# Splitting the layer-norm apply over ScalarE and VectorE, with a deeper mask look-ahead, in a two-layer kernel

**Profile.** How to read it: one execution, slowest core, us unless ns; L and a number is a source line. 1 busy time by engine, 2 the same in 40 slices (tenths; PEclk the granted TensorE clock), 3 DMA queues, 4 the chain that set the end, 5 groups by cost and what they waited for, 6 DMA issues and landing times.

```text
span 3184.0 us, 49197 instructions; the slowest of 8 cores (3152.9 to 3184.0 us)
## 1 busy us (share of the span) xinstructions
PE 2417.5 (76%) x21109; PEld 1953.5 (61%) x21109; DVE 894.4 (28%) x1573; ACT 403.5 (13%) x417; POOL 90.6 (3%) x158
## 2 busy tenths in 40 slices
PE   1375756566675888888629999779999479969993
PEld 1254545445563776776428888658888368857883
DVE  1635344444433111111122222332222222231221
ACT  0011010101123122122220000110000210020002
POOL 2000000000000000000000000000000000000000
PEclk9587868777787999999859999889999789989996
DMA  9766565747240645646572233203233565423443
GB/s 104 123 147 120 121 128 113 144 102 155 58 105 11 150 110 129 141 108 135 162 185 83 83 110 83 83 12 99 83 107 86 162 178 145 137 82 103 142 126 119
DMA packets 264256, 364.00 MB, mean 114 GB/s; under 512 B 38626, under 2 KB 173794, under 8 KB 249570
## 3 DMA queue, kind: packets, MB, share of 16 engines
q1 hardware_dynamic: 204602, 207.66, 22.9%
q0 software_dynamic: 50224, 119.63, 22.7%
q10 hardware_dynamic: 9216, 33.56, 2.7%
HBM read 377.69 MB, written 102.76 MB: 151 GB/s over the span
## 4 chain that ended last, share of the span: by engine, by line
PE 70%; ACT 9%; DMA 8%; DVE 6%; issue 5%; POOL 0%; ACTq 0%; DVEq 0%; SPq 0%; POOLq 0%
PE pmm L476 60%; ACT wtb L442 6%; DMA out<-outstg 4%; PE pmm L471 3%; DVE wstg L408 2%; PE pT L601 2%; DMA xnat<-xin 2%; DVE bs2t L344 2%; ACT xnat L707 2%; PE pT L429 2%; ACT outstg L689 1%; DMA mstg<-mask 1%; PE pH L845 1%; PE pmm L485 1%; DMA wstg<-w 1%
## 5 line engine op out<-in xcount | busy, mean ns | idle before, releaser
L476 PE MATMUL pmm<-wtb,x1t 128*128 128x256 bf16 x16384 | 1931.9, 278 | 0.0
L476 PEld LDWEIGHTS pmm<-wtb,x1t 128*128 128x128 bf16 x16384 | 1588.0, 99 | 264.1 <-issue 2.7
L496 DVE SCALAR_TENSOR_TENSOR xnat<-pmm,xnat 128x256 bf16<-128x256 f32 x512 | 217.4, 425 | 1752.5 <-PE pmm L485 906.9
L442 ACT ACTIVATE wtb<-pT 128x1024 bf16<-128x1024 bf16 x256 | 247.8, 1022 | 1198.0 <-PE pT L429 1196.9
L429 PE MATMUL pT<-ident,wstg 128*128 128x128 bf16 x2048 | 182.5, 249 | 263.5 <-DVE wstg L408 193.9
L429 PEld LDWEIGHTS pT<-ident,wstg 128*128 128x128 bf16 x2048 | 148.0, 112 | 297.1 <-issue 292.8
L601 PE MATMUL pT<-ident,xnat 128*128 128x128 bf16 x1024 | 115.9, 302 | 191.0 <-DMA xnat<-xin 154.5
L500 DVE BATCH_NORM_STATS2 bnbt<-xnat 128x6 f32<-128x256 bf16 x512 | 218.7, 427 | 53.1 <-DVE xnat L496 0.5
L601 PEld LDWEIGHTS pT<-ident,xnat 128*128 128x128 bf16 x1024 | 99.3, 138 | 207.5 <-issue 205.1
L471 PE MATMUL pmm<-wtb,ones 1*128 1x256 bf16 x512 | 143.2, 280 | 53.0 <-ACT wtb L442 50.8
L654 ACT ACTIVATE stdt<-vpe 128x1 f32<-128x1 f32 x32 | 6.5, 203 | 1336.5 <-DVE vpe L647 1336.5
(11 more groups left out here) (54 smaller groups left out, 335.5 us busy)
## 6 DMA issues: line engine op xcount, KB each, us to landing
wts<-wtb SPq DMA_DIRECT2D x32, 2112.0 KB, 16.0
mstg<-mask POOLq DMA_DIRECT2D x32, 1024.0 KB, 10.0
wstg<-w POOLq DMA_DIRECT2D x32, 1024.0 KB, 10.0
wstg<-wb POOLq DMA_DIRECT2D x32, 1024.0 KB, 9.5
out<-outstg ACTq DMA_DIRECT2D x64, 512.0 KB, 3.4
xnat<-xin POOLq DMA_DIRECT2D x16, 1024.0 KB, 11.1
wstg<-am POOLq DMA_DIRECT2D x1, 1024.0 KB, 10.8
wstg<-bm POOLq DMA_DIRECT2D x8, 128.0 KB, 10.1
```

Source lines behind the costliest of these rows:

```text
L442: sC.inc(sc.activation(wtb[slw][:, :].rearrange("p (kt n) -> p kt n", n=NCW) [:, gp * 8:(gp + 1) * 8, sub * 128:sub * 128 + 128], pT[kk][: ...
L476: mm = t.matmul(pmm[bk][:, 0:NCW], x1t[:, kt * maxchunk + i * 128: kt * maxchunk + (i + 1) * 128], wtb[sl][:, kt * NCW:(kt + 1) * NCW], st ...
L496: sV.inc(v.scalar_tensor_tensor(sl_ap, pmm[bk][:, 0:NCW], 1.0, sl_ap, ALU.mult, ALU.add))
```

**Timings so far.**

| what | value |
|---|---|
| time, median of 2 runs | 3420.53 us (3418.66 to 3422.41) |
| the profiled execution's own time | 3185.51 us |
| its span on the slowest core | 3184.0 us |
| TensorE matmul, busy | 2417.5 us (76%) |
| VectorE, busy | 894.4 us (28%) |
| ScalarE, busy | 403.5 us (13%) |
| chain of waits: main matmuls (L476) | 60% of the span |
| chain of waits: output stores landing | 4% |
| chain of waits: in-place normalisation (L707) | 2% |
| chain of waits: output normalisation (L689) | 1% |

**Task.**

```python
bm = mask.reshape(Nb, 32, Kb, 32).sum(axis=(1, 3)) > 0
w  = (weight.reshape(Nb, 32, Kb, 32) * bm[:, None, :, None]).reshape(N, K)
x  = layernorm(x + x @ w.T + bias)

probs = softmax(x @ Wr.T)                 # 8 experts
topk_p, topk_i = top_k(probs, 2)          # normalised to a sum of 1, scattered into w
h    = einsum('ti,eri->ter', x, A)        # rank 16
lora = einsum('ter,te,eor->to', h, w, Bm) * 2
x    = layernorm(x + x @ Wb.T + bias + lora)
```

**Change tried.** Three things are changed. Each normalised tile is split: after layer 0 ScalarE takes columns 0 to 2047 and VectorE columns 2048 to 4095; in the output ScalarE takes quarters 0 and 2, and VectorE quarters 1 and 3, whose stores go out on SyncE's queue. The mask is loaded and reduced in halves of 2048 columns through four buffers of half the size. The mask pipe is run two tiles further ahead of the weights (tiles 0 to 7 loaded, 0 to 5 finished, before the first weight block).

```diff
-        mstg = [sbuf("mstg0", [128, D], BF16), sbuf("mstg1", [128, D], BF16)]
+        mstg = [sbuf(f"mstg{i}", [128, D // 2], BF16) for i in range(4)]
...
         def maskpipe_a(ntt):
...
+            for hf in range(2):
+                sl = (ntt * 2 + hf) % 4
...
+                    sV.inc(v.tensor_reduce(
+                        bs2t[s4][:, hf * 64:(hf + 1) * 64].unsqueeze(2),
+                        mstg[sl][:, :].rearrange("p (kb j) -> p kb j", j=32),
+                        AX, ALU.add))
...
                 maskpipe_b(2)
+                maskpipe_a(6)
                 maskpipe_b(3)
+                maskpipe_a(7)
+                maskpipe_b(4)
+                maskpipe_b(5)
...
-                        for ntt in (nci * 2 + 4, nci * 2 + 5):
+                        for ntt in (nci * 2 + 6, nci * 2 + 7):
                             if ntt < KT:
                                 maskpipe_b(ntt)
-                        for ntt in (nci * 2 + 6, nci * 2 + 7):
+                        for ntt in (nci * 2 + 8, nci * 2 + 9):
                             if ntt < KT:
                                 maskpipe_a(ntt)
...
+                    if qt % 2 == 0:
...
+                    else:
+                        @block.vector
+                        def _(v, i=i, pd=pd, qt=qt, ob=ob, of=of):
+                            if qt == 1:
+                                v.wait_ge(sV.h, pd)
+                            if of is not None:
+                                v.wait_ge(of[0].h, of[1])
+                            sV.inc(v.tensor_scalar(
+                                ob[:, :],
+                                xnat[:, i * D + qt * 1024:
+                                     i * D + (qt + 1) * 1024],
+                                rstdt[:, i:i + 1], nmbt[:, i:i + 1],
+                                ALU.mult, ALU.add))
...
+                        @block.sync
+                        def _(sy, i=i, qt=qt, ob=ob, vv=vv):
+                            sy.wait_ge(sV.h, vv)
+                            hres[0] = hdma(
+                                sy,
+                                write_out[t0 + i * 128:t0 + (i + 1) * 128,
+                                          qt * 1024:(qt + 1) * 1024],
+                                ob[:, :])
...
                     sC.inc(sc.activation(
-                        xnat[:, i * D:(i + 1) * D],
-                        xnat[:, i * D:(i + 1) * D],
+                        xnat[:, i * D:i * D + 2048],
+                        xnat[:, i * D:i * D + 2048],
                         AF.Identity, bias=nmbt[:, i:i + 1],
                         scale=rstdt[:, i:i + 1]))
...
+                @block.vector
+                def _(v, i=i, pd=pd):
+                    v.wait_ge(sV.h, pd)
+                    sV.inc(v.tensor_scalar(
+                        xnat[:, i * D + 2048:i * D + 4096],
+                        xnat[:, i * D + 2048:i * D + 4096],
+                        rstdt[:, i:i + 1], nmbt[:, i:i + 1],
+                        ALU.mult, ALU.add))
+                return [(sC, sC.n), (sV, sV.n)]
...
                     def _(g, i=i, apw=tuple(apw), nt0=t0s[c + 1]):
-                        g.wait_ge(sC.h, apv)
+                        for ss, vv in apw:
+                            g.wait_ge(ss.h, vv)
                         in_g[0] = gdma(
```

More of the change, by code:

```diff
@@ L179, in build_program @@
             "wstg_free": [None, None],
-            "mstg_free": [0, 0],
+            "mstg_free": [0, 0, 0, 0],
             "maskpipe_free": [0, 0],
@@ L326, in maskpipe_a, with _ @@
         def maskpipe_a(ntt):
-            sl = ntt % 2
             s4 = ntt % 4
[L329 to L348, removed]
+            for hf in range(2):
+                sl = (ntt * 2 + hf) % 4
+                gres = [None]
+                @block.gpsimd
+                def _(g, ntt=ntt, hf=hf, sl=sl):
+                    if state["mstg_free"][sl]:
+                        g.wait_ge(sV.h, state["mstg_free"][sl])
+                    gres[0] = gdma(
+                        g, mstg[sl][:, :],
+                        mask[ntt * 128:(ntt + 1) * 128,
+                             hf * (D // 2):(hf + 1) * (D // 2)])
+                gs, gv = gres[0]
+                @block.vector
+                def _(v, hf=hf, sl=sl, s4=s4, gs=gs, gv=gv,
+                      bf2=(bs2_free[s4] if hf == 0 else None)):
+                    v.wait_ge(gs.h, gv)
+                    if bf2 is not None:
+                        v.wait_ge(bf2[0].h, bf2[1])
+                    sV.inc(v.tensor_reduce(
+                        bs2t[s4][:, hf * 64:(hf + 1) * 64].unsqueeze(2),
+                        mstg[sl][:, :].rearrange("p (kb j) -> p kb j", j=32),
+                        AX, ALU.add))
+                state["mstg_free"][sl] = sV.n
             red_ready[ntt] = sV.n
@@ L668, in ln_prep, with ln_apply @@
             state["prep_done"][i] = sV.n
-        def ln_apply(i, write_out=None, t0=0, extra=None):
+        def ln_apply(i, write_out=None, t0=0):
             pd = state["prep_done"][i]
@@ L674, in ln_apply @@
                 for qt in range(4):
-                    slo = state.setdefault("outslot", [0])
-                    k = slo[0] % 2
-                    slo[0] += 1
+                    k = qt % 2
                     ob = outstg[k]
                     of = ofree[k]
[L681 to L698, removed]
@@ L699, in ln_apply, with _ @@
-                    ofree[k] = (sSs[(gidx2[0] - 1) % NS],
-                                sSs[(gidx2[0] - 1) % NS].n)
+                    if qt % 2 == 0:
+                        @block.scalar
+                        def _(sc, i=i, pd=pd, qt=qt, ob=ob, of=of):
+                            if qt == 0:
+                                sc.wait_ge(sV.h, pd)
+                            if of is not None:
+                                sc.wait_ge(of[0].h, of[1])
+                            sC.inc(sc.activation(
+                                ob[:, :],
+                                xnat[:, i * D + qt * 1024:
+                                     i * D + (qt + 1) * 1024],
+                                AF.Identity, bias=nmbt[:, i:i + 1],
+                                scale=rstdt[:, i:i + 1]))
+                            sc.wait_ge(sC.h, sC.n)
+                            sdma(sc,
+                                 write_out[t0 + i * 128:t0 + (i + 1) * 128,
+                                           qt * 1024:(qt + 1) * 1024],
+                                 ob[:, :])
+                        ofree[k] = (sSs[(gidx2[0] - 1) % NS],
+                                    sSs[(gidx2[0] - 1) % NS].n)
+                    else:
[3 more added lines that the diff above has]
+                                v.wait_ge(sV.h, pd)
+                            if of is not None:
+                                v.wait_ge(of[0].h, of[1])
+                            sV.inc(v.tensor_scalar(
+                                ob[:, :],
+                                xnat[:, i * D + qt * 1024:
+                                     i * D + (qt + 1) * 1024],
+                                rstdt[:, i:i + 1], nmbt[:, i:i + 1],
+                                ALU.mult, ALU.add))
+                        vv = sV.n
+                        hres = [None]
+                        @block.sync
[3 more added lines that the diff above has]
+                                sy,
+                                write_out[t0 + i * 128:t0 + (i + 1) * 128,
+                                          qt * 1024:(qt + 1) * 1024],
+                                ob[:, :])
+                        ofree[k] = hres[0]
@@ L701, in ln_apply, with _ @@
+                return [(sC, sC.n), (sV, sV.n)]
             else:
                 @block.scalar
-                def _(sc, i=i, pd=pd, extra=extra):
+                def _(sc, i=i, pd=pd):
                     sc.wait_ge(sV.h, pd)
-                    if extra is not None:
-                        sc.wait_ge(extra[0].h, extra[1])
                     sC.inc(sc.activation(
-                        xnat[:, i * D:(i + 1) * D],
-                        xnat[:, i * D:(i + 1) * D],
+                        xnat[:, i * D:i * D + 2048],
+                        xnat[:, i * D:i * D + 2048],
@@ L710, in _ @@
                         AF.Identity, bias=nmbt[:, i:i + 1],
                         scale=rstdt[:, i:i + 1]))
-            return sC.n
+                @block.vector
+                def _(v, i=i, pd=pd):
[5 more added lines that the diff above has]
+                        ALU.mult, ALU.add))
@@ L804, in build_program @@
             for i in range(nt):
-                apv = ln_apply(i)
-                x2t_i = transpose_tile(i, [(sC, apv)])
+                apw = ln_apply(i)
+                x2t_i = transpose_tile(i, apw)
                 router_tile(i, i % 2, x2t_i)
@@ L871, in build_program @@
             for i in range(nt):
-                apv = ln_apply(i, write_out=out, t0=t0)
```

(6 more changed lines are left out.)

**After the run.** The kernel now needs 1.6% more time.

| kernel | time, median (lowest to highest), runs | ratio to the kernel before, 95% interval |
|---|---|---|
| before | 3216.60 us (3173.84 to 3422.41), 10 | |
| changed | 3230.68 us (3226.13 to 3517.88), 13 | 1.0164 [1.0114, 1.0214] |

The change makes the kernel 1.6% slower; the interval reaches just past 2%. In some executions of either kernel one die ran at a lower clock and the time was longer; the ratio leaves these out, and the two runs of before that the prediction started from (3418.66 and 3422.41 us) are as long as such executions, though their clock is not on record.

What follows compares the result with a forecast made beforehand. The prediction held that the hand-over, not TensorE, sets the end in the ten tile changes between chunks. Its terms summed to 37 to 72 us; it took +40, giving 3460 us, range 3432 to 3495.

Steps and rivals of the forecast that it cites:

- The loop of a tile: Hand-overs between token chunks: VectorE's quarters, load and copies run serially, 17.5 to 20 us a tile; 20 to 50 lost.
- The weight loads behind the stores: Change to the short chunk: weight loads queue behind odd quarters' stores and two further tiles; about 15 to 20 us lost.
- Between the layers: Split activation between layers: 13 tiles lose about 0.7 us each, 3 first tiles gain 1.9; +4 us.
- The tail: End of the kernel: the two staging slots still wait for their stores; −2 us.
- The mask look-ahead: Preamble: two 4.4 us mask reductions only move into it; about 0.
- Idle given back as clock: Whole kernel: some idle may return as TensorE clock, one reason for taking +40 from 37 to 72; no own size.
- The rival: Hand-overs: fast loads make the serial loop free, TensorE regains clock, tail and mask pay; 3405 us, no chance of its own.

Runs made afterwards that it cites:

- all three orders mended: Changed kernel with weight loads ahead of stores, VectorE's next-tile quarters ahead of copies, first matmul's count taken after the last copy: 3170.88 us, 0.9966 of before.

**Why the direction held and the time did not.**

**The main cause of the slowdown is program order at the two hand-overs between token chunks** (a hand-over runs from the last main matmul of one chunk to the first of the next). On the mean of the cores they grew by 57 us, from 108.1 to 130.2 and from 77.6 to 112.4 us, and everything else together got 16 us shorter. The change gave VectorE half of each output tile's normalisation and put these quarters of a tile where VectorE must first finish copying the tile loaded before. That makes a loop of one tile at a time, read from the changed kernel's trace: quarter, store, quarter (4.5 us), load (10.2), transposes and copies (4.6), with short gaps 19.8 us from load to load, where the tiles had followed each other every 15.3 us. With only this order changed, VectorE normalising a tile ahead, the hand-overs fell to 106.4 and 92.2 us and the kernel from 1.0164 to 1.0030 of the time before. With the whole output normalisation put back on ScalarE, and the rest of the change kept, it took 0.9958.

The Trainium skill, "DMA: Bandwidth & Descriptors", section "Issuing engines are not separate DMA queues", says that transfers issued by different engines run interleaved on the same 16 DMA engines. No run here tests that by itself, but the traces are in line with it: with half of the stores on another queue and the order alone mended, the hand-over's rate was 205 GB/s, against 197 before, and an input load took longer to land there (12.6 us at the median, 11.0 before). The 174 GB/s of the changed kernel show the loop and not the queues.

**The time itself, 3460 us in 3432 to 3495, missed** (3230.68 us was measured), and the step that failed is the level from which the sum started, not the mechanism: the loss was added to 3420.53 us, the median of two runs, although the profiled execution beside it took 3185.51. Later runs of the kernel before gave 3173.43 us at the lowest and 3179.56 at the median of 25. As a share the forecast was +1.2% (0.3 to 2.2) and the measurement +1.6%, or 52 us on 3179.56. That is within the 2% that was held likeliest, though its interval (1.14 to 2.14%) reaches past it.

**The loop of a tile** was foreseen at 17.5 to 20 us and a loss of 20 to 50 us over ten tiles. It came out at its upper end: 19.8 us for the tile on the trace, and 44 us by the run that changed the order alone. The lower end rested on a load of perhaps 7 us if it ran free of stores. No run shows that: in the hand-over to chunk 1 a store or two still went out within 2 us of each load's issue, and even the last two loads, with one store each, took 10.0 us to the first transpose.

**The weight loads behind the stores**, together with the two tiles of the longer chunk that are only normalised and stored, were foreseen to cost 15 to 20 us at the change to the short chunk. The size was about right and one cause was missed. Starting from the changed kernel, putting the weight loads first gave 5.8 us there (112.4 to 106.6) and a second edit 12.1 us (to 94.5), 17.9 us in all. That second edit changed a count: TensorE's first matmul waits for VectorE's counter as it stands at the end of the output loop, and since the change that includes the quarters of the two tiles, which have nothing to do with its input. With VectorE's order mended beforehand the same two edits gave 8.4 us (92.2 to 83.8) and 4.6 us (to 79.2). The prediction had seen the two tiles delay the weight loads and not that TensorE waited on the tiles themselves.

**Between the layers** the forecast was +4 us; it was −1.5. VectorE's half took 0.79 us, against an estimate of 1.2 that had no row behind it, so the 13 later tiles lost about 0.2 us each (a period of 10.65 us, from 10.42, on the mean of the cores) and the three first tiles gained 1.6 us each. The Trainium skill, "VectorE: DVE Perf Modes", section "The perf-mode tier table (the rule you actually need)", gives 693 ns for a `tensor_scalar` over 2048 bf16 elements in SBUF, its fastest mode; the trace has 795 ns for such an instruction, and the measurement decides.

**The tail**, from the last matmul to the end, was forecast at −2 us because the two staging slots still wait for their stores. It shortened by 7.5 us, but so it did by 7.1 with the output put back as before (41.4 us). The stretch up to the last store hardly moved (38.6 us before, 38.3 after). The gain is GpSimd's drain at the program's closing barrier, which fell from 9.70 to 2.51 us on every core; the one difference in GpSimd's program that all seven kernels with the short drain share is the mask loads (64 of half the size for 32), but no run changed them alone, so the cause stays open.

**The mask look-ahead** was forecast at about 0, two reductions only moving into the preamble. The preamble and the first layer together came out 6.8 us shorter, and in the traces of six further kernels that keep this part between 0.4 us longer and 8.5 shorter. Behind that sum stand two opposite moves: the first main matmul came 4 to 13 us later in the seven kernels (151.8 us before, 158.7 in the changed kernel), and layer 0 from there on took 12 to 14 us less in all of them (776.8 us before, 763.1 in the changed kernel). The gain in the layer is clear. What is left of it after the preamble is not settled, because the preambles of one run's cores differ by some 30 us.

**Idle given back as clock**, a reason for taking +40 out of a sum of 37 to 72, did not show: layer 0 of the chunk after the first hand-over took 368.0 us, and 366.9 before. The granted clock there was 0.99 or more of full speed, the 2.4 GHz level, in both kernels, so there was nothing to give back. The traces did differ by about +42 us on the mean of the cores, near the +40, but by luck: the hand-overs lost 57 us, and the 16 us gained elsewhere were mostly not foreseen.

**The rival**, that the loads land so fast alone that the loop costs nothing and the time falls to 3405 us, failed because a load still took about 10 us and VectorE waited for it in every tile.

**What to carry to other kernels.**

Before work moves to an idle engine, read what stands behind it in that engine's program: an engine with 28% of its time busy can still be the one that waits, and here one reordering of the same instructions was worth 1.3%. Check every shared counter whose value is taken "now": work added to the engine that advances it silently joins what others wait for. When a profile puts a wait down to an engine, look whether that engine had not long been done. And when a profiled execution and the timed runs differ by 7%, forecast a ratio, or settle the level first.

**What the runs showed that was not expected.**

With VectorE normalising a tile ahead, more overlap made each input load slower (12.6 us at the median instead of 10.0) and still shortened the tile from 19.8 to 15.6 us. With all three orders mended, the output normalisation split over two engines was no faster than on ScalarE alone (0.9966 and 0.9958 of the time before). GpSimd's drain at the closing barrier took 9.70 us on all eight cores of the kernel before and 2.51 us on all cores of the seven kernels with the change's mask part.
